# A fourth staging place for expert weights, earlier weight scales, and four tiles transposed by TensorE

## Chip, cores and metric

One core of one Trainium2 chip. The metric is the device time of one execution of the program in microseconds, as the median of the runs shown.

## What is computed

The input x has 32 x 64 rows of 512 numbers, 2048 tokens. Each batch row has a 64x64 matrix, looked up in a table by an index; the conditioned rows are x transformed by it. They are normalised (root mean square) and go to a mixture of 8 experts, of which each token uses two, and to one shared expert. x is added at the end.

```
xc = einsum('bct,bcd->bdt', x, cond_w[cond])
h = xc * rsqrt(mean(xc*xc) + 1e-6) * rms_weight
probs = softmax(h @ router_w);  topv, topi = top_k(probs, 2);  topv /= sum(topv)
expert(h, e) = (silu(h @ w_gate[e]) * (h @ w_up[e])) @ w_down[e]
out = x + sum_k topv[k] * expert(h, topi[k]) + shared_expert(h)
```

D is 512, the inner width F is 256. All large products are made in three parts of f16 (high and low halves of both operands), so each weight is scaled by a power of two and split into a high half (by ScalarE) and a low half (by VectorE).

## The kernel before

The tokens lie in 16 tiles of 128. The program is written out by hand: each engine has its own list, and the engines meet only at semaphores.

**First phase.** For b = 0 to 7 two tiles are conditioned on TensorE (`condition`, L1120), squared and normalised on ScalarE (L976, L982, the high half of h), and VectorE makes the low half (`h_low`, L687). SP then issues one DMA transpose for each tile (`turn_h`, L405) into hT, and TensorE computes the router's logits of tiles that lie transposed (`route`, L1128). Pairs of tiles for the block-diagonal matrices are laid by VectorE in `bd` (L682). Beside this the shared expert's weights are split: VectorE's `gate_up_low(0, c)` follows tiles 10 to 13, `down_low(0)` ends its list (L761 to L778). TensorE's list of the phase is L1263 to L1273; then comes `gate_up(0)`.

**Steps.** 55 steps t follow, one tile of 128 rows each. Steps 0 to 7 are the shared expert on tiles 0 to 7, steps 8 to 46 are routed (each works for one expert on gathered rows), 47 to 54 are the shared expert on tiles 8 to 15. In step t TensorE runs `gate_up(t)` (L1146, 12 matmuls), `fold` and `spread` of an expert if they are due, `down(t-2)` (L1190), `transpose_a(t-1)`, and for every second routed step `turn_rows(t+2)` (L1167, eight transposes of gathered rows that ScalarE lifts out in L1038). ScalarE runs `silu_gate(t)`, due work on weights, `take_y(t-2)`, `scale_rows(t)`, `a_high(t-1)`, further due work on weights. VectorE runs `gated(t)`, due work, `a_low(t-1)`, further due work.

**Experts' order and tables.** After step 1 VectorE chooses the experts (`choose`, L786, which waits for all 16 tiles' logits), `order_experts` sorts them by load and releases the weight loads; steps 2 to 5 make the tables of rows (`invert` on TensorE, `slot_tables` and `step_tables` on VectorE).

**Preparation of expert n.** The weights (1.5 MB in three DMAs) are loaded by SP (`load_expert`, L391) into one of three places of `stage`, place n % 3; expert n has to wait until expert n-3 is split. Then come `weight_sums` (ScalarE, two of 1.04 us) and `down_max` (VectorE), `fold` (TensorE transposes the maxima), `widest` (VectorE), `spread` (TensorE), `weight_scale` (VectorE), and the halves: `gate_up_high` and `down_high` on ScalarE, `gate_up_low` and `down_low` on VectorE. The functions at L281 to L307 give the step in which each is due: `need(n)` is the first step that can use expert n, 8 + 4(n-1). For expert 1 before: sums in step 4, fold in 5, scale in 6, halves in 6 and 7, `down_low` in 8. For expert 2: sums in 5 and 6, fold in 7, scale in 8. Expert 3: sums in 7 and 8, fold in 10. `gate_up(8)` waits for expert 1's low halves (L1157).

Expert 4's load stands in SP's list in step 10, behind the DMA transpose of step 12's rows. `h` (6 slots) holds tiles 10 to 15 until they are stored in `h_rows`; then its first slots hold `one_hot_row` and its last the step tables (`late`). POOL gathers the rows of step t+4 (`gather`, L577) and scatters the results.

## Time and profile before

| | |
|---|---|
| three runs | 348.25, 346.06, 344.63 us; median 346.06 |
| the profiled execution | 345.71 us, span from first to last instruction 344.0 us |
| busy share of the span | TensorE 82%, VectorE 65%, ScalarE 57%, GpSimd 40% |
| mean granted TensorE clock | 0.925 of full speed |
| DMA | 70.68 MB, 205 GB/s on average |

Times in rows are microseconds from the span's start. PE is TensorE, PEld its weight loads, DVE VectorE, ACT ScalarE, POOL GpSimd, SPq SyncE's queue of DMA issues. A bracket at a row's end tells how long the engine had been idle and who released it ("issue": nothing that the profile shows). The granted clock is 1.00 at 2.4 GHz and 0.50 at 1.2 GHz.

### The profile page before, as it was taken

The numbers are of one execution on the slowest core, as the hardware profiler recorded it, in microseconds if no ns is written. First come the engines' busy times: TensorE is split into PE (matmuls) and PEld (weight loads), VectorE is DVE, ScalarE is ACT, GpSimd is POOL, SyncE is SP. The second block draws the span as 40 slices with busy tenths as digits, with TensorE's granted clock in tenths as the row PEclk, the third lists the DMA queues.
The fourth block names the chain that finished last, engine by engine and source line by source line (L and its number), as shares of the span: only waits on it lengthen the run. The fifth ranks groups of instructions, "written<-read, shape, count | busy, mean of one in ns | idle before, by whom it ended". The sixth has DMA issues, their size and how long they took to land.

```text
span 344.0 us, 5883 instructions
## 1 busy us (share of the span) xinstructions
PE 281.5 (82%) x1570; PEld 142.7 (41%) x1570; DVE 223.2 (65%) x655; ACT 195.2 (57%) x377; POOL 138.2 (40%) x149
## 2 busy tenths in 40 slices
PE   1569597767468877999999989999999999999350
PEld 0224444324123433555555545555555555544110
DVE  4257747888933865677778767776533334458896
ACT  1387925262653637888888868767555544344600
POOL 4786200233320624344545425444444322108640
PEclk9987879989869998999999999999999999999755
DMA  6999999393640497958586675555577697399945
GB/s 223 350 224 166 151 211 393 128 381 134 156 120 2 120 276 142 274 134 268 150 238 220 168 258 152 125 151 141 141 249 229 200 252 135 89 362 374 365 158 210
DMA packets 71838, 70.68 MB, mean 205 GB/s; under 512 B 50682, under 2 KB 50682, under 8 KB 71808
## 3 DMA queue, kind: packets, MB, share of 16 engines
q1 hardware_dynamic: 65056, 53.00, 55.0%
q0 software_dynamic: 6752, 17.31, 16.1%
q8 instruction: 15, 0.25, 0.3%
q14 instruction: 15, 0.12, 0.1%
HBM read 41.72 MB, written 20.71 MB: 181 GB/s over the span
## 4 chain that ended last, share of the span: by engine, by line
PE 42%; DVE 28%; ACT 11%; issue 10%; DMA 5%; POOL 2%; SPq 1%; ACTq 0%; DVEq 0%; POOLq 0%
PE pG L1162 23%; PE pY L1205 13%; DVE stage L921 4%; DVE a L881 3%; DVE amax L884 3%; DMA stage<-in_L_ffn_w_down_dram 2%; ACT aT L1032 2%; PE pT L1187 2%; ACT W L1002 2%; PE pL L1177 2%; DMA cw<-in_L_cond_weights_dram,cond_idx 1%; DVE mx L701 1%; ACT silu L1018 1%; POOL cw L529 1%; DVE r L888 1%
## 5 line engine op out<-in xcount | busy, mean ns | idle before, releaser
L1162 PE MATMUL pG<-W,ring 128*128 (+1 forms) x564 | 132.1, 385 | 3.4 <-issue 3.4
L1205 PE MATMUL pY<-W,aT 128*128 (+1 forms) x330 | 85.4, 397 | 19.5 <-DVE aT L898 18.9
L1162 PEld LDWEIGHTS pG<-W,ring 128*128 128x128 f16 x564 | 55.4, 100 | 61.5 <-issue 7.1
L592 POOL DMA_INDIRECT y_rows<-y,to_rows x39 | 39.5, 1013 | 94.6 <-ACT y L1049 94.6
L1205 PEld LDWEIGHTS pY<-W,aT 128*128 128x128 f16 x330 | 31.8, 100 | 60.1 <-DVE aT L898 14.7
L585 POOL DMA_INDIRECT ring<-h_rows,from_rows x39 | 43.2, 1107 | 19.2 <-issue 19.2
L898 DVE TENSOR_TENSOR aT<-pT,aT 128x256 f16<-128x256 f32 x55 | 23.3, 424 | 42.4 <-ACT aT L1032 41.7
L1049 ACT ACTIVATE y<-pY,y_scale 128x512 f32<-128x512 f32 x47 | 32.2, 685 | 31.0 <-PE pY L1205 30.9
L1025 ACT ACTIVATE a_scaled<-a,r 128x256 f32<-128x256 f32 x55 | 27.6, 503 | 28.0 <-DVE r L888 27.1
L881 DVE SCALAR_TENSOR_TENSOR a<-pG,h,silu 128x256 f32<-128x256 f32 x39 | 18.8, 481 | 27.5 <-ACT silu L1018 27.4
L1018 ACT ACTIVATE silu<-pG,h 128x256 f32<-128x256 f32 x39 | 18.4, 472 | 25.2 <-PE pG L1162 25.2
L743 DVE SCALAR_TENSOR_TENSOR W<-stage,row_scl,W 128x512 f16<-128x512 f32 x36 | 26.7, 750 | 6.1 <-ACT W L1002 6.1
L1002 ACT ACTIVATE W<-stage,row_scl 128x512 f16<-128x512 f32 x36 | 25.4, 716 | 4.9 <-DVE row_scl L728 4.9
L996 ACT ACTIVATE W<-stage 128x1024 f16<-128x1024 f32 x18 | 18.9, 1050 | 14.3 <-DMA stage<-in_L_ffn_w_down_dram 9.8
L575 POOL TENSOR_TENSOR y<-y,W 128x512 f32<-128x512 f32 x8 | 10.1, 1262 | 39.9 <-ACT y L1049 39.7
L1187 PEld LDWEIGHTS pT<-ident,a_scaled 128*128 128x128 f32 x110 | 21.8, 198 | 9.0 <-issue 1.9
L1162 PE MATMUL pG<-W 128*128 128x512 f16 x96 | 24.5, 409 | 0.6 <-DVE W L743 0.6
L884 DVE TENSOR_REDUCE amax<-a 128x1 f32<-128x256 f32 x55 | 23.1, 420 | 1.9
L606 POOL TENSOR_TENSOR W<-W 128x512 f32<-128x512 f32 x12 | 17.6, 1491 | 15.8 <-ACT W L1076 15.8
L1187 PE MATMUL pT<-ident,a_scaled 128*128 128x128 f32 x110 | 22.5, 287 | 0.0
L1032 ACT ACTIVATE aT<-pT 128x256 f16<-128x256 f32 x55 | 20.2, 368 | 1.9 <-PE pT L1187 1.9
L1038 ACT ACTIVATE ring<-pL 128x1024 f16<-128x1024 f16 x19 | 19.4, 1019 | 0.0
(179 smaller groups left out, 320.3 us busy)
## 6 DMA issues: line engine op xcount, KB each, us to landing
W<-y_rows SPq DMA_DIRECT2D x16, 512.0 KB, 8.3
W<-in_x_dram SPq DMA_DIRECT2D x8, 512.0 KB, 4.6
stage<-in_L_ffn_w_gate_dram SPq DMA_DIRECT2D x8, 512.0 KB, 4.4
stage<-in_L_ffn_w_up_dram SPq DMA_DIRECT2D x8, 512.0 KB, 5.6
stage<-in_L_ffn_w_down_dram SPq DMA_DIRECT2D x8, 512.0 KB, 7.3
out_dram<-stage SPq DMA_DIRECT2D x16, 256.0 KB, 2.0
h_rows<-W SPq DMA_DIRECT2D x5, 512.0 KB, 6.2
base<-y SPq DMA_DIRECT2D x8, 256.0 KB, 4.1
```

Of the source, the lines that this page charges most:

```text
L585: g_.indirect_dma_start(out=rows[:, s, :], out_offset=None, in_=h_rows, in_offset=IndirectOffsetOnAxis(ap=from_rows[:, t - R0:t - R0 + 1], ...
L592: g_.indirect_dma_start(out=y_rows, out_offset=IndirectOffsetOnAxis(ap=to_rows[:, t - R0:t - R0 + 1], axis=0), in_=y[:, t % RING, :], in_o ...
L743: ins = v.scalar_tensor_tensor(gu_chunk(W[:, n, 1, 0:GU], c), gu_chunk(stage[:, n % ST, 0:GU], c), row_scl[:, n % 2, c:c + 1], gu_chunk(W[ ...
L881: v.scalar_tensor_tensor(a[:, k, :], pG[k][:, F:2 * F], gate_scale(t), silu[:, k, :], ALU.mult, ALU.mult).then_inc(a_ready, 1)
L884: v.tensor_reduce(amax[:, k:k + 1], a[:, k, :], AX.X, ALU.max, apply_absolute_value=True).then_inc(row_scales, 1)
L1002: sc.activation(gu_chunk(W[:, n, 0, 0:GU], c), gu_chunk(stage[:, n % ST, 0:GU], c), ACT.Copy, scale=row_scl[:, n % 2, c:c + 1]).then_inc(g ...
L1025: sc.activation(a_scaled[:, t % 2, :], a[:, t % 2, :], ACT.Copy, scale=r[:, t:t + 1]).then_inc(as_ready, 1)
L1032: sc.activation(aT[:, t % 2, 0, :], a_bank(t), ACT.Copy).then_inc(ahi_ready, 1)
L1049: sc.activation(y[:, s, :], pY[t % 2][:, :], ACT.Copy, scale=y_scale[:, t:t + 1]).then_inc(y_ready, 1)
L1162: ins = t_.matmul(pG[t % 2][:, :].rearrange("p (m f) -> p m f", m=2), rows_of(t)[:, u * DC + c, :], gu_chunk(W[:, e, w, 0:GU], c), start=( ...
L1187: ins = t_.transpose(a_bank(t)[:, c * P:(c + 1) * P], chunks[:, c, :], ident[:, :])
L1205: ins = t_.matmul(pY[t % 2][:, :], aT[:, t % 2, u, c * P:(c + 1) * P], W[:, e, w, GU + c * D:GU + (c + 1) * D], start=(c == 0 and m == 0), ...
```

## The change

Six parts.

1. A fourth staging place. `stage3` lies over slots 2 to 5 of `h` and the two slots behind it, which now hold `bd`. Expert 4 goes there, and is loaded by SP in step 5, ahead of the transpose of step 8's rows, as soon as `invert` is done. Experts 5 to 8 take the places 1, 2, 0, 3 and are loaded when expert n-4 is split, four steps earlier than before. The last loads (`load_sums`) are four steps earlier too. Tiles 14 and 15 lie in slots 0 and 1 now, where `late` is.
2. Expert 1: the scale (`spread` and `weight_scale`) comes in step 5, the step of its fold, at the end of TensorE's list and behind `step_tables` on VectorE; all four parts of the high and low halves come in step 6, `down_low` in step 7.
3. Experts 2 and 3: expert 2's sums come in steps 6 and 7, its fold in 8, scale and first halves in 9, later halves in 10. Expert 3's sums come in 8 and 9; its fold stays in 10.
4. For expert 2, not 1, the first two `gate_up_high` stand behind `a_high` in ScalarE's list.
5. Tiles 9, 11, 13 and 15 of h are transposed by TensorE (`cross`, eight transposes into `pT`), and VectorE copies them to hT (`lift_cross`); SP issues no DMA transpose for them. `cross` of a tile waits for the lift of the one before.
6. `y_scale` is computed with a tensor_scalar in place of a tensor_tensor; `store_h` waits for its tiles itself.

In the diff, every `stage[:, n % ST, ...]` becomes `staged(n)[...]` and every `stage_loaded[n % ST]` becomes `stage_loaded[slot_of(n)]` in the functions on weights; these lines are left out, as is SP's `if not crossed_by_pe(i)` ahead of `turn_h(i)` and h_tile's new slot, `h[:, (i - HE + 2) % HL]`.

```diff
-        h = sb("h", [P, HL, 2 * D], F16)
-        one_hot_row = h[:, :, :].rearrange("p s d -> p (s d)")[:, 0:TOP * NT * P].rearrange("p (m s) -> p m s", s=P)
+        h_and_bd = sb("h_and_bd", [P, HL + 2, 2 * D], F16)
+        h = h_and_bd[:, 0:HL, :]
+        bd = h_and_bd[:, HL:HL + 2, :].rearrange("p s d -> p (s d)").bitcast(F32).rearrange("p (k t) -> p k t", t=P)
+        stage3 = h_and_bd[:, 2:HL + 2, :].rearrange("p s d -> p (s d)").bitcast(F32)
+        one_hot_row = h_and_bd[:, 2:HL, :].rearrange("p s d -> p (s d)")[:, 0:TOP * NT * P].rearrange("p (m s) -> p m s", s=P)
         ring = sb("ring", [P, 2, RING, 2 * D], F16)
...
         expert = sb("expert", [P, NR], I32)
-        late = h[:, 4:HL, :].rearrange("p s d -> p (s d)").bitcast(F32)
...
+        pCross = pT[:, :].bitcast(F16).rearrange("p (c t) -> p c t", t=P)
...
         routed = sem("routed")
-        stage_loaded = [sem(f"stage_loaded{s}") for s in range(ST)]
...
+        def slot_of(n):
+            return (0, 1, 2, 0, 3)[n] if n < 5 else slot_of(n - ST - 1)
         def loads_of(n):
-            return n // ST + (1 if n % ST else 0)
+            return 1 if n < 5 else 2
+        def staged(n):
+            return stage[:, slot_of(n), :] if slot_of(n) < ST else stage3
         def need(n):
...
-            return (4, 5)[n - 1] + m * (n - 1) if n < 3 else need(n) - 9 + m
+            return (4, 6)[n - 1] + m * (n - 1) if n < 3 else need(n) - (8 if n == 3 else 9) + m
         def fold_at(n):
-            return (5, 7)[n - 1] if n < 3 else need(n) - 6
+            return (5, 8)[n - 1] if n < 3 else need(n) - 6
+        def scale_at(n):
+            return fold_at(n) + (n > 1)
         def high_at(n, c):
-            return 6 + c // 2 if n == 1 else need(n) - 4 + (c + 1) // 2
+            return 6 if n == 1 else 9 + c // 2 if n == 2 else need(n) - 4 + (c + 1) // 2
         def low_at(n, c):
-            return 6 + (c + 2) // 3 if n == 1 else high_at(n, c)
+            return high_at(n, c)
         def down_low_at(n):
             return sum(not turned_by_pe(u) for u in range(R0, t + 1) if u % RING == t % RING)
+        def crossed_by_pe(i):
+            return i in (9, 11, 13, 15)
+        def crossed(i):
+            return (i - 7) // 2
         def scales_of(t):
...
+        def down_scale(t):
+            return step_scale[:, scales_of(t) - 1, 1, t - R0:t - R0 + 1] if routed_step(t) else unscale[:, 1, 0:1]
...
-                s = n % ST
-                if n >= ST:
-                    sp.wait_ge(gu_lo_ready, n - ST + 1)
-                    sp.wait_ge(dn_lo_ready, n - ST + 1)
+                s = slot_of(n)
+                if n == 3:
+                    sp.wait_ge(gu_lo_ready, 1)
+                    sp.wait_ge(dn_lo_ready, 1)
+                if n == 4:
+                    sp.wait_ge(cond_done, NT)
+                    sp.wait_ge(inverse_ready, 1)
+                if n > 4:
+                    sp.wait_ge(gu_lo_ready, n - ST)
+                    sp.wait_ge(dn_lo_ready, n - ST)
+                part = staged(n).rearrange("p (o w) -> p o w", o=1)
                 e = bass.ds(sp.value_load(order_i[0:1, n - 1:n], min_val=0, max_val=E - 1), 1)
                 gate = w_gate.rearrange("e (p c) f -> p e (c f)", c=DC)[:, e, :]
                 up = w_up.rearrange("e (p c) f -> p e (c f)", c=DC)[:, e, :]
                 down = w_down.rearrange("e (p c) d -> p e (c d)", c=FC)[:, e, :]
-                sp.dma_start(stage[:, s:s + 1, 0:DC * F], gate).then_inc(stage_loaded[s], 16)
-                sp.dma_start(stage[:, s:s + 1, DC * F:GU], up).then_inc(stage_loaded[s], 16)
-                sp.dma_start(stage[:, s:s + 1, GU:WE], down).then_inc(stage_loaded[s], 16)
+                sp.dma_start(part[:, :, 0:DC * F], gate).then_inc(stage_loaded[s], 16)
+                sp.dma_start(part[:, :, DC * F:GU], up).then_inc(stage_loaded[s], 16)
+                sp.dma_start(part[:, :, GU:WE], down).then_inc(stage_loaded[s], 16)
...
-                source = h_early[:, 2 * b:2 * b + 2, :] if 2 * b < HE else h[:, 2 * b - HE:2 * b - HE + 2, :]
+                sp.wait_ge(h_ready, 2 * b + 2)
+                source = h_early[:, 2 * b:2 * b + 2, :] if 2 * b < HE else h[:, (2 * b - HE + 2) % HL:(2 * b - HE + 2) % HL + 2, :]
...
                 if g == 0:
-                    sp.wait_ge(gu_lo_ready, NE)
-                    sp.wait_ge(dn_lo_ready, NE)
+                    sp.wait_ge(gu_lo_ready, NE - 1)
+                    sp.wait_ge(dn_lo_ready, NE - 1)
...
                         load_y(i)
+                if t + 3 == R0:
+                    load_expert(4)
                 if R0 <= t + 3 < N and not turned_by_pe(t + 3):
                     turn_rows(t + 3)
-                for n in range(ST + 1, NE):
-                    if t == down_low_at(n - ST) + 2:
+                for n in range(5, NE):
+                    if t == down_low_at(n - ST - 1) + 2:
                         load_expert(n)
                 for g in range(4):
-                    if t == down_low_at(E) + 2 + 2 * g:
+                    if t == down_low_at(E - 1) + 2 + 2 * g:
                         load_sums(g)
                 if 0 <= t - 3 < R0:
                     store_base(t - 3)
...
             diagonals(2)
+            def lift_cross(i):
+                dve.wait_ge(h_crossed, crossed(i))
+                v.tensor_copy(hT[:, i], pCross).then_inc(h_turned[i], 16)
             for b in range(NP):
+                if crossed_by_pe(2 * b - 3):
+                    lift_cross(2 * b - 3)
                 for i in (2 * b, 2 * b + 1):
                     h_low(i)
                 if b + 3 < NP:
...
                     gate_up_low(0, 3)
+            lift_cross(2 * NP - 3)
+            lift_cross(2 * NP - 1)
             down_low(0)
...
                 v.reciprocal(r[:, one], q[:, one]).then_inc(row_scales, 1)
-                if not routed_step(t):
-                    v.tensor_tensor(y_scale[:, one], q[:, one], unscale[:, 1, 0:1], ALU.mult).then_inc(row_scales, 1)
-                else:
-                    u = slice(t - R0, t - R0 + 1)
-                    v.tensor_tensor(y_scale[:, one], q[:, one], step_scale[:, scales_of(t) - 1, 1, u], ALU.mult).then_inc(row_scales, 1)
+                v.tensor_scalar(y_scale[:, one], q[:, one], down_scale(t), None, ALU.mult).then_inc(row_scales, 1)
...
                     if t == fold_at(n):
                         widest(n)
-                    if t == fold_at(n) + 1:
+                    if n > 1 and t == scale_at(n):
                         weight_scale(n)
...
+                if t == scale_at(1):
+                    weight_scale(1)
                 for n in range(1, NE):
...
                         weight_sums(n, 0)
-                    if n > 1 and t == high_at(n, 0):
+                    if n != 2 and t == high_at(n, 0):
                         gate_up_high(n, 0)
-                    if n > 1 and t == high_at(n, 1):
+                    if n != 2 and t == high_at(n, 1):
                         gate_up_high(n, 1)
...
                         weight_sums(n, 1)
-                    if n == 1 and t == high_at(n, 0):
+                    if n == 2 and t == high_at(n, 0):
                         gate_up_high(n, 0)
-                    if n == 1 and t == high_at(n, 1):
+                    if n == 2 and t == high_at(n, 1):
                         gate_up_high(n, 1)
...
+            def cross(i):
+                pe.wait_ge(h_ready, i + 1)
+                if crossed(i) == 1:
+                    pe.wait_ge(ident_ready, 1)
+                    pe.wait_ge(wscale_ready, 1)
+                else:
+                    pe.wait_ge(h_turned[i - 2], 16)
+                for c in range(2 * DC):
+                    ins = t_.transpose(pCross[:, c, :], h_tile(i)[:, c * P:(c + 1) * P], ident16[:, :])
+                ins.then_inc(h_crossed, 1)
             def route(i):
...
                     spread(0)
+                if crossed_by_pe(2 * b - 3):
+                    cross(2 * b - 3)
                 if b >= 4:
                     route_pair(b - 4)
+            cross(2 * NP - 3)
             route_pair(4)
+            cross(2 * NP - 1)
             route_pair(5)
             e = [0] * (N + 1)
...
                     if t == fold_at(n):
                         fold(n)
-                    if t == fold_at(n) + 1:
+                    if n > 1 and t == scale_at(n):
                         spread(n)
...
                 if 1 <= t <= N:
                     transpose_a(t - 1)
+                if t == scale_at(1):
+                    spread(1)
                 if turned_by_pe(t + 2):
                     turn_rows(t + 2)
```

## Rows read from the trace of the kernel before

**Rows 1.** Stretches of the span: us, busy of each engine, TensorE clock, DMA share, GB/s.

```profile
43.40:93.00 49.60, 36.22 (x253) 18.05 (x253) 39.44 (x112) 20.25 (x41) 11.79 (x9) 0.91 0.77 241
93.00:139.00 46.00, 35.08 (x165) 17.30 (x166) 26.44 (x85) 25.01 (x47) 15.10 (x13) 0.87 0.55 128
139.00:206.00 67.00, 65.98 (x365) 34.41 (x362) 50.01 (x168) 53.52 (x99) 30.42 (x29) 1.00 0.72 216
```

**Rows 2.** Waits of TensorE, whole span: us in total, times, longest.

```profile
PE pY L1205 <- DVE aT L898: 18.9, 8, 4.5
...
PE pC L1249 <- DVE mx L701: 4.0, 1, 4.0
```

**Rows 3.** Timeline, TensorE: the first gate and up product.

```profile
43.47 4.41 PE L1162 MATMUL pG<-W 128*128 128x512 f16 x12 [0.60 <-DVE W L743]
```

**Rows 4.** Timeline: eight transposes at either clock, and three operations of VectorE.

```profile
31.64 0.46 DVE L685 COPY bd<-cw 64x128 f32<-64x128 f32 x2
...
54.13 0.34 DVE L790 TENSOR_SCALAR logits<-pL,router_unscale 128x128 f32<-128x128 f32 x1
...
54.83 0.29 DVE L792 TENSOR_TENSOR cw<-logits,red 128x128 f32<-128x128 f32 x1
...
97.01 1.06 PE L1177 MATMUL pL<-ident,ring 128*128 128x128 f16 x8
...
113.61 0.61 PE L1177 MATMUL pL<-ident,ring 128*128 128x128 f16 x8
```

**Rows 5.** Timeline, VectorE, first phase: start, us, what.

```profile
38.48 1.40 DVE L743 SCALAR_TENSOR_TENSOR W<-stage,row_scl,W 128x512 f16<-128x512 f32 x2
...
40.68 1.41 DVE L690 SCALAR_TENSOR_TENSOR h<-pC,rstd,h 128x512 f16<-128x512 f32 x2 [0.80 <-ACT h L982]
...
43.33 1.40 DVE L690 SCALAR_TENSOR_TENSOR h<-pY,rstd,h 128x512 f16<-128x512 f32 x2
```

**Rows 6.** Timeline, VectorE, steps 5 to 7.

```profile
86.50 0.47 DVE L841 TENSOR_TENSOR h<-position,iota_e 128x312 f32<-128x312 f32 x1
...
88.31 0.15 DVE L718 TENSOR_SCALAR mxc<-pC 128x1 f32<-128x1 f32 x1
...
91.77 1.21 DVE L701 TENSOR_REDUCE mx<-stage 128x1 f32<-128x1024 f32 x1
```

**Rows 7.** Timeline, ScalarE, step 6.

```profile
90.27 1.33 ACT L1002 ACTIVATE W<-stage,row_scl 128x512 f16<-128x512 f32 x2 [1.12 <-DVE row_scl L728]
...
91.51 1.04 ACT L996 ACTIVATE W<-stage 128x1024 f16<-128x1024 f32 x1
```

**Rows 8.** Timeline, TensorE, products of steps 7 to 14.

```profile
94.07 2.72 PE L1205 MATMUL pY<-W,aT 128*128 128x512 f16 x6 [0.62 <-issue]
...
101.46 4.43 PE L1162 MATMUL pG<-W,ring 128*128 x12 [3.39 <-issue]
...
107.66 2.75 PE L1162 MATMUL pG<-W,ring 128*128 x12
...
119.30 2.75 PE L1162 MATMUL pG<-W,ring 128*128 x12
...
133.50 3.79 PE L1162 MATMUL pG<-W,ring 128*128 x12
...
139.10 2.75 PE L1162 MATMUL pG<-W,ring 128*128 x12
```

**Rows 9.** Timeline: what waits for the weights of experts 4 and 8.

```profile
128.34 1.06 ACT L996 ACTIVATE W<-stage 128x1024 f16<-128x1024 f32 x1 [4.74 <-DMA stage<-in_L_ffn_w_down_dram]
...
206.39 1.47 PE L1205 MATMUL pY<-W,aT 128*128 x6 [1.40 <-DVE aT L898]
```

**Rows 10.** DMA issues of 82:84 and of 122:123, us to landing.

```profile
ring<-h_rows,from_rows POOLq DMA_INDIRECT x1, 3.5
...
ring<-h_rows,from_rows POOLq DMA_INDIRECT x1, 11.6
```

**Rows 11.** DMA issues of the whole span, us to landing.

```profile
ring<-ring SPq DMA_TRANSPOSE x20, 3.5
```

More of the change, by code:

```diff
@@ L175, in adaln_moe_kernel @@
         expert = sb("expert", [P, NR], I32)
-        late = h[:, 4:HL, :].rearrange("p s d -> p (s d)").bitcast(F32)
+        late = h[:, 0:2, :].rearrange("p s d -> p (s d)").bitcast(F32)
         is_at = late[:, 0:E * NR].rearrange("p (e t) -> p e t", t=NR)
@@ L228, in adaln_moe_kernel @@
         routed = sem("routed")
-        stage_loaded = [sem(f"stage_loaded{s}") for s in range(ST)]
+        stage_loaded = [sem(f"stage_loaded{s}") for s in range(ST + 1)]
         wsum_ready = sem("wsum_ready")
@@ L467, in _ @@
             for i in range(NT):
-                turn_h(i)
+                if not crossed_by_pe(i):
+                    turn_h(i)
             for b in range(HE // 2, NP):
@@ L1007, in down_high @@
                 act.wait_ge(wscale_ready, n + 1)
-                sc.activation(W[:, n, 0, GU:WE], stage[:, n % ST, GU:WE], ACT.Copy, scale=scl[:, n % 2, 1:2]).then_inc(dn_hi_ready, 1)
+                sc.activation(W[:, n, 0, GU:WE], staged(n)[:, GU:WE], ACT.Copy, scale=scl[:, n % 2, 1:2]).then_inc(dn_hi_ready, 1)
             def silu_gate(t):
```

18 lines of the change are left out of this document (9 added, 9 removed).

## The prediction

> **What bounds the kernel now.** I read the stretches of the span first, then the waits, then the timeline around the first and the last instruction of each edited step. From 139 to 206 us TensorE is busy 65.98 of 67.00 us at full clock: there nothing but its own work counts. From 43.4 to 93 it is busy 36.2 of 49.6 us while VectorE has 39.4, and from 93 to 139 it is busy 35.1 of 46.0 us, at a mean clock of 0.87 [rows 1]. The reader is to see that the time to be won lies in these two stretches, in waits and in matmuls at the lower clock. By waits, TensorE stands 18.9 us in all before `down` for `a_low`, and 4.0 us once before expert 2's fold for `down_max` [rows 2]. All steps up to 13 form one chain: the first product, choice of experts, order, loads, tables, expert 1, so a delay of the first product goes through to the end.
>
> **Part 5, transposes by TensorE.** Before, `gate_up(0)` starts at 43.47, released by VectorE's last `gate_up_low(0)`, not by a transpose [rows 3]. So the four DMA transposes saved are worth nothing there. What is added lies on the path: in TensorE's list `cross(15)` stands ahead of `gate_up(0)`, and it waits for the lift of tile 13, which stands in VectorE's list behind `h_low(15)`.
> Price of a lift (1024 f16 elements from PSUM): the trace has none on VectorE. For 128 elements a tensor_scalar from PSUM takes 0.34 us and a tensor_tensor 0.29, and two copies of 128 elements take 0.46, 0.23 each [rows 4]. An element costs 1.03 ns: 1.21 us for 1024 against 0.29 for 128 [rows 4, 6]. A copy that is 0.06 us below the tensor_tensor saves the time of some 64 of 128 elements, so copies seem to take two at a time from SBUF. If a lift does so too, it takes 0.34 us and 384 more element times, 0.74 us; at one element at a time 0.34 us and 896 more, 1.27 us. I take 0.75, because its bytes are those of 512 f32 elements, of which `h_low` takes 0.70 (a pair 1.40) [rows 5]; both ends are kept.
> The Trainium skill (VectorE: DVE Perf Modes, Why PSUM operands drop a tier) says that an operand in PSUM allows two 16-bit elements a cycle, but only one fp32. By its table of cycles, 120 + 512, a lift would be an estimated 0.66 us; the 0.34 us of the f32 row from PSUM neither supports nor denies it.
> Walk: VectorE reaches the lift of tile 9 at 39.80 (38.48 and two of 0.66) and is free until 40.68, when ScalarE's half of tile 12 is there [rows 5]; this lift is hidden (at 1.27 it costs 0.3). The lift of tile 11 delays `h_low(14)` from 43.33 to 44.0; both parts of tile 15 end at 45.4. Lift of 13 until 46.1. `cross(15)`: eight transposes, 0.61 us at full clock or 1.06 at half [rows 4], the next can start at 46.9; then the 24 small router matmuls, 0.6. `gate_up(0)` starts at 47.5: **4.0 us late**. With lifts of 1.27 it would be 5.5; with crosses at full clock and cheap lifts 3.5; if TensorE, busy since 46.1, is at full clock earlier within `gate_up(0)` (4.41 us, against 2.75 for a warm one [rows 3, 8]), up to 0.8 comes back: 2.7. Its cover, VectorE's slack, is gone behind tile 14, so nothing hides it later; VectorE is the bound until step 5.
>
> **Part 2 and 3, steps 5 to 11.** Times now are in the clock of before, without the 4.0. In step 5 `spread(1)` waits on TensorE for `widest(1)`, and behind it stands only `gate_up(6)`, late by 0.7 us, which is idle time later. VectorE ends `step_tables` at 86.97 and now runs the scale at once instead of `gated(6)`, which took it to 88.31; from there to ScalarE's start on the scale at 90.27 are 1.96 us [rows 6, 7]. So ScalarE can start at 88.95. It has a price: ScalarE's two high halves (1.33) and expert 2's first sum (1.04) [rows 7] stand ahead of `take_y(4)`, `scale_rows(6)` and `a_high(5)`, which ends at 92.7 instead of 89.1. `a_low(5)` ends at 93.1 and `down(5)` starts at 93.15; before it started at 94.07, behind expert 2's fold [rows 8], which is no longer there. It is cold as before (2.72). VectorE's four low halves of 0.66 run from 93.05 to 95.7. TensorE comes out of `down(5)`, `transpose_a` and `turn_rows(9)` at **96.85**, when expert 1 is ready: `gate_up(8)` starts there instead of at 101.46, and its idle 3.39 [rows 8] goes. Gain 4.6 us.
> What is late next: `fold(2)` in step 8 waits for `down_max(2)` (1.21 [rows 6]), which follows `a_low(6)` (98.2) and `down_low(1)`: 100.6. `down(6)` 1.5 us and `transpose_a` follow, `gate_up(9)` starts at 102.35 (107.66 before): 5.3. Step 9 has only a `spread` more: 2.75 + 0.3 + 1.5 + 0.4, so `gate_up(10)` starts at 107.3. In step 10 a new wait: `down_max(3)` comes behind the scale of expert 2 (until 109.25), `a_low(8)` and two low halves, and ends at 112.15, while `gate_up(10)` ends at 110.05. TensorE stands 2.1 us at `fold(3)`. `gate_up(11)`: 114.0 instead of 119.30 [rows 8], 5.3. `gate_up(12)`: 119.2.
>
> **Part 1, the fourth place.** Expert 4's sum waited 4.74 us for its weights, and through `take_y` and `a_high` TensorE's `down(10)` too; the clock fell, and `gate_up(13)` took 3.79 instead of 2.75 us [rows 8, 9]. Now the load is issued at 80.5, after `invert`, and needed at 117.9. From `gate_up(14)` at 139.10 to `down` of step 28 at 206.39 a step takes 4.5 us on average [rows 8, 9], and steps 12 and 13 have the same kinds of work. So `gate_up(14)` starts at 119.2 + 9.1 = 128.3 instead of 139.10. **Gain to there 10.8 us.** At the end of expert 8's quarter the same wait stood once more on the path, 1.40 us on TensorE [rows 9]. It goes too: **12.2**. The loads issued earlier cost issue time on SP (some 2 us each) ahead of transposes that have over 5 us to spare; `load_sums` and the steps from 37 on are off the path. Part 6: one operation for another of the same size, nothing.
>
> **Sum.** 345.71 + 4.0 - 12.2 = 337.5 for the profiled execution. It was 0.35 below the median, so 337.9 us; minus 8.2, or 2.4%.
>
> **Rivals.**
> (a) *Backlog takes the gain of steps 5 to 8.* The high halves of expert 1 stand ahead of `a_high(5)`, and one late semaphore there holds ScalarE, VectorE and TensorE in turn; then only the two waits for weights go (4.3 + 1.5 of slow matmuls + 1.4 = 7.2), and against the 4.0 remain 3.2: 342.8. For it: ScalarE already stood before the scale (it started on it when VectorE was done), and VectorE is busy 39.4 of 49.6 us in that stretch [rows 1]. Against: I count 0.9 us of gain at `down(5)` even so.
> (b) *The load gets in the way of the gathers.* Beside expert 4's load a gather took 11.6 us to land, the one at 82.7 took 3.5 [rows 10]. The load stands now right before the latter. Its rows must be transposed (3.5 us [rows 11]) before 96.85: 82.7 + 11.6 + 3.5 = 97.8, and the chain behind it and the cold restart cost 1 to 3 us: 340.5. Against: with the 3.5 us of before the rows lie ready at 89.7, 7 us early, so only the worst case of the trace decides.
> (c) *Slower: the clock doesn't come back.* New idle times stand at 89.5 (3.6 us), 99.6 (1.0) and 110 (2.1). At 1.2 GHz the twelve matmuls of a step take 5.1 instead of 2.6 us and `down` 2.7 instead of 1.5, 3.7 us a step in all. From three slow steps on the gain of 8.2 is eaten; with six (8 to 13) it is 22 us less about 8 of waits that they fill: 351.5. For it: `down(5)` (2.72) and `gate_up(8)` (4.43) were slow after such idle times, and the stretch has a clock of 0.87 [rows 1, 8]. Against: 4.43 and not 5.1 shows that the clock rose within `gate_up(8)`, and `gate_up(9)` took 2.75 [rows 8].
> (d) *The transposes cost more than one lift and one cross.* With lifts of 1.27 and crosses at half clock, 5.5 instead of 4.0: 339.4. This is in the likeliest one's own range.
> (e) *The exchange of transposes pays.* If `gate_up(0)` hangs on landings more than its one wait shows, part 5 costs nothing or gives the 0.60 us of idle before it [rows 3]: 337.9 - 4.0 - 0.6 = 333.3.
> The Trainium skill (VectorE: DVE Perf Modes, The three transpose paths) has a TensorE transpose of 128x128 at 390 ns and a DMA one at 1309 ns, by which the exchange would be a gain. The row's wait ends with VectorE's halves and not with a DMA [rows 3]; it does not bear on the durations.
>
> **How the numbers follow.** Forecast (with d) 0.55, its own range 334 to 341. (a) 0.18, (b) 0.12, (c) 0.06, (e) 0.04, nothing gained for reasons unseen 0.05. The range reaches up to (a) and down to (e): 333.0 to 343.5. A measurement of this kernel can tell some 1%, 3.5 us, from no change: faster than 342.6 are the forecast, (b), (e) and a third of (a), 0.77; within 1% two thirds of (a) and half of the unseen, 0.15; slower 0.08.
>
> **What would show it.** First product at about 47.5 in the profile after (43.47 before), with `cross(15)` waiting for VectorE: right for part 5; at or below 44, wrong. `gate_up(8)` starting about 0.6 us earlier than 101.46 in absolute time (4.0 late, 4.6 won) with no idle before it; `fold(3)` with some 2 us of wait; no wait of `weight_sums` for a DMA after step 5; `gate_up(14)` at 132.3. If the start at step 8 is later than 104, (a) or (b); if products behind step 9 take over 4 us each, (c).

## The result, and the profile after

The changed kernel takes 342.62 us (median of 20 runs) where the kernel before took 345.61 in the runs beside it: ratio 0.992, 95% interval 0.9896 to 0.9945. The forecast was a gain of 8.2 us; 3.0 came. The profiled execution took 342.24 us (its span is 340.5), 3.5 us less than the 345.71 of before: 4.7 us short of the forecast. In the experiments ratios are compared, since the kernel before itself came out at 345.6 to 347.0 us beside different runs. A ratio is formed from the fast runs alone, so it is not exactly the quotient of the two medians.

First the three stretches of the span, with the bounds moved to where the steps now lie (us, busy of PE, PEld, DVE, ACT and POOL, TensorE clock, DMA share, GB/s):

```profile
43.40:96.00 52.60, 40.85 (x317) 21.94 (x317) 36.97 (x112) 18.04 (x36) 9.52 (x8) 0.84 0.68 233
96.00:136.00 40.00, 32.50 (x159) 16.33 (x160) 28.78 (x85) 26.64 (x51) 17.07 (x15) 0.91 0.62 159
136.00:206.00 70.00, 69.68 (x386) 36.62 (x384) 54.21 (x178) 57.11 (x105) 31.29 (x31) 1.00 0.65 196
```

The last is as full as before [rows 1], and a little fuller: 69.68 of 70.00 us, the wait before `down` of step 28 is gone. In the middle one TensorE still stands 7.5 of 40 us. Its waits from 43 to 206 us name what is new there:

```profile
PE pY L1263 <- DVE aT L942: 4.8, 4, 2.3
PE pC L1307 <- DVE mx L740: 3.1, 1, 3.1
PE pT L1183 <- DVE W L803: 2.7, 2, 2.3
...
PE pC L1307 <- ACT W L1042: 1.2, 1, 1.2
```

L1307 is `fold`, L740 `down_max`, L1042 `weight_sums`, L1183 `cross`, L803 the lift. A fold waits for both of the former; for the one at 104.73 the view names ScalarE, but VectorE's `down_max(2)` is what ends last, by its row:

```profile
103.41 1.21 DVE L740 TENSOR_REDUCE mx<-stage 128x1 f32<-128x1024 f32 x1
```

It ends at 104.62, and the sum was done by 103.8. The timeline of TensorE shows the first phase (start, us, line, operation, idle before it). L1193 is `route`, the router's small matmuls:

```profile
46.22 1.01 PE L1183 MATMUL pT<-ident,h_and_bd 128*128 128x128 f16 x8 [0.32 <-DVE W L803]
47.02 0.82 PE L1193 MATMUL pL<-router,W 128*128 128x8 f16 x24
```

and behind them `gate_up(0)` starts at 47.70 (before: 43.47 [rows 3]). Then the same engine from `down(5)` in step 7 to step 14. L1220 is `gate_up`, L1263 `down`:

```profile
97.09 1.75 PE L1263 MATMUL pY<-W,aT 128*128 128x512 f16 x6 [2.31 <-DVE aT L942]
...
100.00 3.51 PE L1220 MATMUL pG<-W,ring 128*128 x12
104.73 0.27 PE L1307 MATMUL pC<-ident,mx 128*3 128x128 f32 x1 [1.22 <-ACT W L1042]
105.94 1.46 PE L1263 MATMUL pY<-W,aT 128*128 128x512 f16 x6 [0.95 <-issue]
...
107.46 2.75 PE L1220 MATMUL pG<-W,ring 128*128 x12
...
112.44 2.75 PE L1220 MATMUL pG<-W,ring 128*128 x12
118.32 0.27 PE L1307 MATMUL pC<-ident,mx 128*3 128x128 f32 x1 [3.13 <-DVE mx L740]
119.22 2.74 PE L1263 MATMUL pY<-W,aT 128*128 x6 [0.63 <-issue]
...
122.11 2.75 PE L1220 MATMUL pG<-W,ring 128*128 x12
...
136.41 2.75 PE L1220 MATMUL pG<-W,ring 128*128 x12
```

The reader is to see that `gate_up(8)` starts 1.5 us before 101.46 [rows 8], without idle time, and that this lead doesn't grow. `gate_up(11)` comes at 122.11, 2.8 us *later* than before (119.30), and `gate_up(14)` at 136.41, 2.7 us earlier than 139.10 [rows 8]. Between 112.44 and 122.11 one wait, one idle time that the profile puts down to no other engine ("issue"; I call it a pause of TensorE's sequencer), and one `down` at half clock follow each other: the granted clock is 0.50 from 119.3 to 121.9, and 1.00 from 104.0 to 107.4, around the `down` of step 8. The table sets the starts of `gate_up` beside the forecast (absolute times: the text's times plus its 4.0).

| us | before | forecast | after | after less forecast |
|---|---|---|---|---|
| `gate_up(0)` | 43.47 | 47.5 | 47.70 | +0.2 |
| `gate_up(8)` | 101.46 | 100.85 | 100.00 | -0.9 |
| `gate_up(9)` | 107.66 | 106.35 | 107.46 | +1.1 |
| `gate_up(10)` | 114.06 | 111.3 | 112.44 | +1.1 |
| `gate_up(11)` | 119.30 | 118.0 | 122.11 | +4.1 |
| `gate_up(14)` | 139.10 | 132.3 | 136.41 | +4.1 |

All of the 4.1 arises from step 8 to step 10, at or behind the two folds. The lead of 0.9 at `gate_up(8)` is used up by the wait before `fold(2)`, whose end VectorE sets.

### The profile page after: what moved, and what is told of

Same layout as the page of the kernel before. It is cut to its first block, busy times and chain, and to the rows that moved or that the text cites. A ratio compares the mean times of both kernels' runs of the same rounds, so it can differ in the third digit from the quotient of the medians.

```text
span 340.5 us, 5956 instructions
## 1 busy us (share of the span) xinstructions
PE 283.5 (83%) x1602; PEld 145.2 (43%) x1602; DVE 226.2 (66%) x659; ACT 194.8 (57%) x377; POOL 136.8 (40%) x149
## 4 chain that ended last, share of the span: by engine, by line
PE 52%; DVE 22%; issue 10%; ACT 8%; POOL 6%; DMA 1%; ACTq 0%; DVEq 0%; POOLq 0%
PE pG L1220 29%; PE pY L1263 16%; POOL cw L568 5%; DVE stage L965 4%; PE pT L1245 2%; DVE a L929 2%; DVE amax L932 2%; PE pL L1235 2%; DVE W L782 2%; ACT aT L1078 2%; ACT W L1048 1%; DVE h_and_bd L901 1%; DVE stage L963 1%; DMA cond_i<-in_itok_B_dram 1%; POOL rstd L579 1%
## 5 line engine op out<-in xcount | busy, mean ns | idle before, releaser
L1220 PE MATMUL pG<-W,ring 128*128 (+1 forms) x564 | 130.2, 381 | 0.0
L1263 PE MATMUL pY<-W,aT 128*128 (+1 forms) x330 | 85.7, 399 | 13.4 <-DVE aT L942 11.6
L1220 PEld LDWEIGHTS pG<-W,ring 128*128 128x128 f16 x564 | 54.8, 99 | 56.5 <-issue 0.9
L1263 PEld LDWEIGHTS pY<-W,aT 128*128 128x128 f16 x330 | 31.9, 100 | 54.7 <-DVE aT L942 13.3
L624 POOL DMA_INDIRECT ring<-h_rows,from_rows x39 | 41.5, 1063 | 19.2 <-issue 19.0
L929 DVE SCALAR_TENSOR_TENSOR a<-pG,h_and_bd,silu 128x256 f32<-128x256 f32 x39 | 18.7, 481 | 23.3 <-ACT silu L1064 23.2
L1064 ACT ACTIVATE silu<-pG,h_and_bd 128x256 f32<-128x256 f32 x39 | 18.4, 471 | 23.3 <-PE pG L1220 23.3
L1220 PE MATMUL pG<-W 128*128 128x512 f16 x96 | 25.0, 416 | 0.0
L782 DVE SCALAR_TENSOR_TENSOR W<-stage,row_scl,W 128x512 f16<-128x512 f32 x28 | 20.5, 751 | 3.3 <-ACT W L1048 3.3
L1245 PE MATMUL pT<-ident,a_scaled 128*128 128x128 f32 x110 | 22.4, 286 | 0.0
L1048 ACT ACTIVATE W<-stage,row_scl 128x512 f16<-128x512 f32 x28 | 19.4, 714 | 3.0 <-DVE row_scl L767 3.0
L1064 ACT ACTIVATE silu<-pG,unscale 128x256 f32<-128x256 f32 x16 | 7.5, 469 | 21.7 <-PE pG L1220 21.7
```

Source lines behind the costliest of these rows:

```text
L624: g_.indirect_dma_start(out=rows[:, s, :], out_offset=None, in_=h_rows, in_offset=IndirectOffsetOnAxis(ap=from_rows[:, t - R0:t - R0 + 1], ...
L782: ins = v.scalar_tensor_tensor(gu_chunk(W[:, n, 1, 0:GU], c), gu_chunk(staged(n)[:, 0:GU], c), row_scl[:, n % 2, c:c + 1], gu_chunk(W[:, n ...
L929: v.scalar_tensor_tensor(a[:, k, :], pG[k][:, F:2 * F], gate_scale(t), silu[:, k, :], ALU.mult, ALU.mult).then_inc(a_ready, 1)
L1064: sc.activation(silu[:, k, :], pG[k][:, 0:F], ACT.Silu, scale=gate_scale(t)).then_inc(silu_ready, 1)
L1220: ins = t_.matmul(pG[t % 2][:, :].rearrange("p (m f) -> p m f", m=2), rows_of(t)[:, u * DC + c, :], gu_chunk(W[:, e, w, 0:GU], c), start=( ...
L1245: ins = t_.transpose(a_bank(t)[:, c * P:(c + 1) * P], chunks[:, c, :], ident[:, :])
```

## Experiments

My theory was that TensorE's list makes the loss: the folds wait for maxima that come late, and `down`, `transpose_a` and the next product stand behind them. Rivals were the crosses' price, a backlog of VectorE and ScalarE whatever TensorE's order, the clock alone, and GpSimd's adds in VectorE's way.

**The crosses.** First taken out of the kernel after, then put alone into the kernel before:

```diff
 def crossed_by_pe(i):
-    return i in (9, 11, 13, 15)
+    return False
...
-lift_cross(2 * NP - 3)
-lift_cross(2 * NP - 1)
...
-cross(2 * NP - 3)
-cross(2 * NP - 1)
```

> The changed kernel with part 5 taken back: all 16 tiles of h go by DMA transpose again, no cross and no lift. Theory (the crosses lie on the path): gate_up(0) starts at 43.5 us again instead of 47.70, everything behind it is 4 us earlier, time 4 us below the changed kernel, ratio to the kernel before 0.981. Rival (the start is late, but slack behind it takes it up, or the DMA transposes were worth as much): within 1 us of the changed kernel, ratio 0.99 to 0.995.

Measured: 339.05 us, ratio 0.9802 (0.9741 to 0.9863). `gate_up(0)` starts at 43.76 and `gate_up(8)` at 96.02, 4.0 us earlier than after. At `gate_up(14)` (134.57) 1.8 us are left of it. The timeline of TensorE, step 8, shows where the rest went:

```profile
96.02 2.76 PE L1218 MATMUL pG<-W,ring 128*128 x12 [0.77 <-issue]
100.75 0.27 PE L1305 MATMUL pC<-ident,mx 128*3 128x128 f32 x1 [1.96 <-ACT W L1040]
101.97 2.72 PE L1261 MATMUL pY<-W,aT 128*128 128x512 f16 x6 [0.96 <-issue]
```

The product is shorter and the wait for the maxima of expert 2 longer; `down(6)` then runs at half clock, 2.72 instead of 1.46 us. `gate_up(9)`, at 104.92, is 2.5 us ahead of the kernel after. Another 1.2 us are lost where `gate_up(11)` takes 3.95 instead of 2.75 us. These are the clocks of one execution, though: over all runs the ratio is 1.2 points below the 0.992 of the kernel after, with intervals apart, some 4 us, as the theory had it (0.981).

The second, the other way round: `cross`, `lift_cross` and `h_crossed` of the change added to the kernel before, with the wait of `store_h` for its tiles (part 6).

> The kernel before with part 5 alone: tiles 9, 11, 13, 15 by TensorE and VectorE. Theory: 4 us slower than before, ratio 1.011 to 1.012, gate_up(0) at 47.7. Rival: no change, ratio 0.998 to 1.002.

Measured: 350.96 us, ratio 1.0154 (1.0093 to 1.0215): by itself this part of the change costs 5.3 us (3.2 to 7.4). `gate_up(0)` starts at 47.97, 4.5 us later than before; `gate_up(8)` at 105.99, also 4.5. Nothing on the way there absorbs the delay.

**The place of expert 3's sums.** The change moved them from steps 7 and 8 to 8 and 9. Here both stand in step 8, and `down_max(3)`, which follows the second, with them:

```diff
 def sums_at(n, m):
-    return (4, 6)[n - 1] + m * (n - 1) if n < 3 else need(n) - (8 if n == 3 else 9) + m
+    return (4, 6)[n - 1] + m * (n - 1) if n < 3 else (R0 if n == 3 else need(n) - 9 + m)
```

> The changed kernel with both sums of expert 3 and its down_max in step 8, where VectorE is light, instead of steps 8 and 9. Theory (the wait of fold(3) in step 10, 3.13 us, and the slow products behind it, take what the forecast missed): fold(3) waits for nothing, down(8) takes 1.5 us instead of 2.74, gate_up(11) starts 3.5 to 4.8 us earlier than 122.11, time 3.5 to 4.5 us below the changed kernel, ratio 0.980. Rival (steps 9 to 12 are bound by the sum of work on VectorE and ScalarE): the wait moves to a_low or to the next step and the time stays within 1 us, ratio 0.99.

Measured: 338.21 us, ratio 0.981 (0.9747 to 0.9873), apart from the 0.9896 to 0.9945 of the kernel after. TensorE in step 10:

```profile
112.37 2.75 PE L1220 MATMUL pG<-W,ring 128*128 x12
114.96 0.27 PE L1307 MATMUL pC<-ident,mx 128*3 128x128 f32 x1
115.80 1.47 PE L1263 MATMUL pY<-W,aT 128*128 x6 [0.57 <-DVE aT L942]
...
117.33 2.75 PE L1220 MATMUL pG<-W,ring 128*128 x12
```

`gate_up(10)` starts as in the kernel after (112.37 against 112.44). The wait of the fold and the slow `down` are gone, in the place of the pause stand 0.57 us for `a_low`, and `gate_up(11)` comes 4.8 us earlier. 0.9 of that go to a new wait of 1.38 us before `down` at 126.43; `gate_up(14)` is at 132.52, where the forecast had 132.3. Both edits together (no crosses, and this):

> Both edits: no crosses, and expert 3's sums in step 8. Theory: the two gains are in different stretches and add up, 8 us below the changed kernel, ratio 0.968 to 0.970, with gate_up(14) at about 128 us. Rival of backlog: 4 us at most, ratio 0.98.

Measured: 336.10 us, ratio 0.9713 (0.9653 to 0.9773), near the theory by time; `gate_up(14)`, at 130.90, is 2.9 us later than it had. What stays is step 8: the fold waits 1.97 us, 1.14 us pass behind it, and `down(6)` takes 2.72 us. (As above it is `down_max(2)` that ends last, at 101.35, 0.1 us before the fold; a later expectation calls it ScalarE's sum.)

**The fourth place and the schedule, each alone**, both without crosses. For the place alone:

```diff
-            return (4, 6)[n - 1] + m * (n - 1) if n < 3 else need(n) - (8 if n == 3 else 9) + m
+            return (4, 5)[n - 1] + m * (n - 1) if n < 3 else need(n) - 9 + m
...
-            return (5, 8)[n - 1] if n < 3 else need(n) - 6
+            return (5, 7)[n - 1] if n < 3 else need(n) - 6
...
-            return fold_at(n) + (n > 1)
+            return fold_at(n) + 1
```

and the places of `spread(1)` and `weight_scale(1)`, `high_at`, `low_at` and the order of ScalarE's list as in the kernel before. `y_scale` stays a tensor_scalar in this kernel, other than the expectation says.

> The kernel before with the fourth staging place alone (the scale, the folds and the sums in the steps of before, y_scale as before, all transposes of h by DMA). Theory, from steps 11 to 14 of the profiles before (119.30 to 139.10, 19.8 us) and after (122.11 to 136.41, 14.3 us): the place is worth 5.5 us there and some 0.9 at the end of expert 8's quarter, so 339.2 us, ratio 0.981; gate_up(11) starts at 119.3 as before and gate_up(14) at 133.6. Rival: the place counts only together with the moved scale and sums, as expert 3's sums and fold then become what is late; then gate_up(14) comes at 137 or later and the time is 343 or more.

Measured: 341.62 us, ratio 0.9863 (0.9826 to 0.9899). From `gate_up(11)` (121.30) to `gate_up(14)` (136.01) 14.7 us pass instead of 19.8. The theory's 0.981 lies a little outside of the interval. The profiled execution reached step 11 2.0 us late: `gate_up(3)` took 4.44 us where the kernel before has 2.75, and `gate_up(8)` 5.30 instead of 4.43. That is one execution's clock, and does not explain the ratio. By time the kernel lies midway between theory and rival (343 us or more). The trace decides for the theory: it has 14.3 us for this stretch, and `gate_up(14)` did not come at 137 or later.

For the schedule alone the places go back to three:

```diff
 def staged(n):
-    return stage[:, slot_of(n), :] if slot_of(n) < ST else stage3
+    return stage[:, n % ST, :]
...
-    if t + 3 == R0:
-        load_expert(4)
```

> The kernel after with three staging places as before and with the crosses taken out: only the moved scale, folds, sums and high halves, and y_scale. Theory: what this part wins at gate_up(8) (96.0 as with no crosses, 5.4 us before 101.46) is mostly lost in step 10 behind fold(3), gate_up(11) starts at 119.5 as in the kernel before, and expert 4's load, which can't start before expert 1 is ready (some 5 us earlier than before), ends some 2 to 5 us earlier: gate_up(14) 136 to 139, time 342.5 to 345.5, ratio 0.99 to 1.0. Rival, by my prediction: the moved schedule keeps 5.3 us at step 11, gate_up(11) 114.0 and time 340.3.

Measured: 341.19 us, ratio 0.9865 (0.9817 to 0.9912). The time lies between the two expectations and decides for neither: the interval holds the rival's ratio and the near end of the theory's (0.99). `gate_up(11)` at 118.48 is near the theory (119.5) and not the forecast (114.0), but `gate_up(14)` came at 132.88, not 136 to 139. On SyncE the last transpose of rows ahead of expert 4's load and the load's issue, then the sums that use it, and the one wait for weights that is left (ScalarE, TensorE):

```profile
108.86 1.25 SPq L457 DMA_TRANSPOSE ring<-ring  x1
...
111.42 0.35 SPq L430 DMA_DIRECT2D stage<-in_L_ffn_w_gate_dram  x1
```

```profile
122.33 1.05 ACT L1032 ACTIVATE W<-stage 128x1024 f16<-128x1024 f32 x1
...
200.66 1.47 PE L1253 MATMUL pY<-W,aT 128*128 x6 [1.35 <-DVE aT L932]
```

Now the kernel before, VectorE's last half of expert 1 (`down_low`) and then SyncE:

```profile
111.94 1.39 DVE L752 SCALAR_TENSOR_TENSOR W<-stage,scl,W 128x1024 f16<-128x1024 f32 x1
```

```profile
115.85 1.25 SPq L427 DMA_TRANSPOSE ring<-ring  x1
...
118.91 0.35 SPq L401 DMA_DIRECT2D stage<-in_L_ffn_w_gate_dram  x1
```

With three places the load has to wait until expert 1's place is free, but that is not what sets its time: the place is free at 113.33 in the kernel before, and at 99.60 here (L783). The load stands in SyncE's list behind the transpose of step 12's rows, which is issued at 115.85 and 108.86. (The expectations of this and of the last experiment give "expert 1 is ready" as the reason.) The schedule brings step 12's rows forward, the issue moves from 118.91 to 111.42, and the sums of expert 4 find their weights: their wait of 4.74 us [rows 9] is gone without a fourth place. Place and schedule bought the same wait. Each alone, with `y_scale` as in the kernel after, gives 1.4%, both together (the first experiment) 2.0%, not 2.8%. Whether it would be enough, with three places, to put the load ahead of that transpose was not tried.

**Part 6 undone.**

```diff
-v.tensor_scalar(y_scale[:, one], q[:, one], down_scale(t), None, ALU.mult)
+v.tensor_tensor(y_scale[:, one], q[:, one], down_scale(t), ALU.mult)
```

> The kernel after with y_scale once more by tensor_tensor (0.14 us beside 0.20 for the tensor_scalar, 48 times). Theory: where TensorE is full a VectorE operation of this size is covered, so no more than 0.3 us changes: 342.3 to 342.6. Rival: from step 16 on each step is longer by 0.05 us through it (TensorE took 104.4 us from gate_up(12) to the end's steps against 104.9), and undone it gives 1 us or more back: at or below 341.6.

Measured: 342.25 us, ratio 0.9886 (0.9847 to 0.9925). The time can't tell the two apart. The trace can: from `gate_up(14)` to `gate_up(29)` it takes 67.65 us (139.98 to 207.63), the kernel after 67.91 (136.41 to 204.32). That is 0.26 us, as the theory has it; the other kernels with crosses and a tensor_scalar take 67.87 to 67.90.

This run shows too how far one profiled execution can be trusted. It took 345.40 us, 3 us above its median, `down(6)` took 2.72 us and `gate_up(11)` 3.98, where the kernel after has 1.46 and 2.75, and `gate_up(11)` starts 3.0 us later than there, at 125.11. An edit of 0.05 us a step explains none of that. Starts are therefore read here together with the length of each product and `down` before them.

**The clock held.** Ten matmuls more in the idle time ahead of `fold(3)`:

```diff
+if n == 3 and t == fold_at(n):
+    for _ in range(10):
+        t_.matmul(pC[1][:, :], W[:, 0, 0, 0:P], W[:, 0, 0, 0:D], start=True, stop=True)
 if t == fold_at(n):
     fold(n)
```

> The kernel after with ten more matmuls (128x512, into a free bank, never read) on TensorE ahead of fold(3) in step 10, which fill most of the 3.13 us of its wait. Theory: of the 4.1 us that my prediction missed in step 10, 1.2 is down(8) at half clock; with TensorE kept busy fold(3) still ends at about 118.6, but down(8) takes 1.5 instead of 2.74 us, gate_up(11) starts at 120.8 instead of 122.1, and the time is 341.3. Rival: down(8) is slow by a wait of its own, or the clock falls for the idle time of steps 8 and 9: then down(8) stays at 2.7 and the time at 342.6 or, as the matmuls delay fold(3), above it.

Measured: 342.33 us, ratio 0.9887 (0.9833 to 0.9941), which holds both expectations. TensorE in step 10:

```profile
112.61 2.75 PE L1220 MATMUL pG<-W,ring 128*128 x12
115.20 2.32 PE L1344 MATMUL pC<-W 128*128 128x512 f16 x10
118.49 0.27 PE L1307 MATMUL pC<-ident,mx 128*3 128x128 f32 x1 [0.97 <-issue]
119.36 1.47 PE L1263 MATMUL pY<-W,aT 128*128 x6 [0.61 <-issue]
...
120.89 2.75 PE L1220 MATMUL pG<-W,ring 128*128 x12
```

The fold stands where it stood (118.3 before the edit), `down(8)` takes 1.47 instead of 2.74 us, and `gate_up(11)` comes at 120.89, expected 120.8. The granted clock from 119.4 to 120.8 is 1.00, where the kernel after has 0.50 behind its fold. So 1.3 us of the loss is the clock that falls in the wait, by the trace of one execution; the rest stays.

**GpSimd's add in VectorE's way.** The add of x runs on 8 of 512 columns, so this kernel leaves most of x out of the rows of tiles 0 to 7:

```diff
-g_.tensor_tensor(one, one, x_all[:, t, :], ALU.add)
+g_.tensor_tensor(one[:, 0:8], one[:, 0:8], x_all[:, t, 0:8], ALU.add)
```

> The kernel after with GpSimd's add of x in tiles 0 to 7 on 8 of 512 columns (it leaves out most of x in these rows of the output). Theory: the 1.04 us of one small VectorE operation of expert 2's scale (0.17 us for expert 1) comes from GpSimd's add of 1.26 us beside it, and delays expert 3's down_max and fold(3) by 0.87 us: with the add cut the operation takes 0.17 us, fold(3) starts 0.9 us earlier behind gate_up(10), and the time falls by 0.5 to 1 us, ratio 0.990. Rival: the operation waits for something else (TensorE's write to the same bank, ScalarE) and still takes 1.0 us; no change.

Measured: 340.59 us (four runs), ratio 0.9853 (0.9791 to 0.9914); the interval overlaps that of the kernel after and holds the expected 0.990, so the time alone decides nothing. First the kernel after, GpSimd and VectorE, then the same VectorE operation here:

```profile
112.74 1.26 POOL L614 TENSOR_TENSOR y<-y,W 128x512 f32<-128x512 f32 x1 [2.10 <-ACT y L1095]
...
112.99 1.04 DVE L762 TENSOR_SCALAR pw<-mxc 128x2 uint32<-128x2 uint32 x1
```

```profile
112.31 0.17 DVE L762 TENSOR_SCALAR pw<-mxc 128x2 uint32<-128x2 uint32 x1
```

The 0.87 us are gone. From the start of `gate_up(10)` to that of `fold(3)` it takes 5.15 us (111.77 to 116.92), where the kernel after takes 5.88: 0.73 us come back. `down(8)` is still at half clock (2.74 us). By the trace this rival is a real but small part of the loss.

**The fold's place in TensorE's list.** From expert 2 on it goes behind `transpose_a`:

```diff
     for n in range(1, NE):
-        if t == fold_at(n):
+        if n == 1 and t == fold_at(n):
             fold(n)
...
     if 1 <= t <= N:
         transpose_a(t - 1)
+    for n in range(2, NE):
+        if t == fold_at(n):
+            fold(n)
```

> The kernel after with each fold from expert 2 on put behind transpose_a in TensorE's list of its step, and nothing else moved. Theory: what was lost in step 10 isn't work but the place of fold(3) in TensorE's list: its maxima come 3.1 us after gate_up(10), and down(8), transpose_a(9) and gate_up(11) stand behind it. With it behind them down(8) runs at once and at full clock (1.5 us), so does down(6) in step 8, and fold(3) waits at most 1.5 us: gate_up(11) starts 3 to 4.5 us earlier than 122.1, the time is 338 to 339, ratio 0.98. Rival: VectorE's and ScalarE's backlog sets step 10 whatever TensorE's list says (the late maxima delay a_low(9) and scale_rows too): gate_up(11) stays at 121 or later and the time at 342.

Measured: 336.98 us, ratio 0.9744 (0.9694 to 0.9794), more than the theory had. TensorE in steps 8 and 10:

```profile
101.38 3.58 PE L1220 MATMUL pG<-W,ring 128*128 x12
104.80 1.46 PE L1263 MATMUL pY<-W,aT 128*128 128x512 f16 x6
106.09 0.39 PE L1245 MATMUL pT<-ident,a_scaled 128*128 128x128 f32 x2
106.32 0.27 PE L1307 MATMUL pC<-ident,mx 128*3 128x128 f32 x1
...
114.82 1.47 PE L1263 MATMUL pY<-W,aT 128*128 x6 [0.67 <-DVE aT L942]
116.12 0.39 PE L1245 MATMUL pT<-ident,a_scaled 128*128 128x128 f32 x2
117.28 0.27 PE L1307 MATMUL pC<-ident,mx 128*3 128x128 f32 x1 [0.77 <-issue]
117.51 2.76 PE L1220 MATMUL pG<-W,ring 128*128 x12
```

This decides between order and backlog. Nothing on VectorE or ScalarE was moved, and even GpSimd's add still holds the same operation up (1.03 us). Yet `gate_up(11)` comes 4.6 us earlier, and no `down` of steps 8 and 10 is slow. From `gate_up(8)` to `gate_up(11)` it takes 16.1 us instead of 22.1 (forecast: 17.15). The rival, that VectorE's and ScalarE's backlog sets step 10 in any order, is out.

The same move, in the kernel without crosses and with expert 3's sums in step 8:

> The kernel of the fourth experiment (no crosses, expert 3's sums in step 8) with the same move of the folds. There fold(2) waits 1.97 us in step 8 for ScalarE's sum, 1.14 us pass behind it and down(6) runs at half clock (2.72 instead of 1.47). Theory: with the fold behind transpose_a these 4.3 us shrink to 1.5 or less; gate_up(9) starts near 102.5 instead of 105.78, the time is 333 us, ratio 0.963. Rival: what is won in step 8 is lost again behind a later wait (scale of expert 2, or a_low), as it was with the crosses taken out: 335.5 to 336.5, ratio 0.97.

Measured: 332.73 us, ratio 0.9631 (0.9582 to 0.968), by time as the theory had it. It has the lowest time of all the kernels here, well below before and after; its interval overlaps that of the kernel it was made from (0.9713). `gate_up(9)` follows `gate_up(8)` after 5.2 us (98.81 to 103.98), where it took 9.1 (96.73 to 105.78). And with three places in it:

> The kernel of the run with the folds behind (no crosses, expert 3's sums in step 8, folds behind transpose_a) with three staging places in place of four. Theory, from the schedule alone: there expert 4's load was issued at 111.4 instead of 118.9 us, because expert 1 was ready earlier, landed before its sums at 122.3, and the 4.7 us of wait were gone without the fourth place; only the 1.35 us before down(26), for expert 8's weights, stayed. So here the place is worth 1.35 us: 334.1 us, ratio 0.967. Rival: in the tighter schedule expert 4's sums (at 118.2 with four places) come before the load can land; ScalarE waits for it 2 to 5 us as in the kernel before, gate_up(13) starts that much later than 124.5: 336 to 339 us, ratio 0.973 or more.

Measured: 333.60 us, ratio 0.9664 (0.9615 to 0.9713). ScalarE's sums for expert 4, and TensorE at the end of expert 8's quarter:

```profile
117.25 1.06 ACT L1032 ACTIVATE W<-stage 128x1024 f16<-128x1024 f32 x1 [2.04 <-DMA stage<-in_L_ffn_w_down_dram]
...
193.86 1.47 PE L1253 MATMUL pY<-W,aT 128*128 x6 [1.15 <-DVE aT L932]
```

ScalarE did wait 2.04 us for the weights, as the rival had it, but it had most of that time to spare: from `gate_up(9)` to `gate_up(13)` it takes 20.9 us with three places and 20.6 with four. On TensorE that is 0.3 us, and 1.15 us for the last wait. The ratio is the theory's 0.967, but by time the two kernels can't be told apart: 0.9664 and 0.9631, with intervals that overlap.

## Why the prediction was wrong

**Part 5 came as forecast.** 4.0 us late at the first product was 4.2 (47.70), a lift at 0.75 us takes 0.69, the last `cross` waits for VectorE's lift and runs at half clock (1.01 us; granted 0.50 from 46.2 to 47.2). The trace agrees with the Trainium skill (VectorE: DVE Perf Modes, Why PSUM operands drop a tier) at 0.69 us for an estimated 0.66: two 16-bit elements at a time out of PSUM. The delay goes through to the end: the crosses alone cost 5.3 us (3.2 to 7.4), and out of the kernel after some 4 us by the ratios. In the one profiled execution without them only 1.8 us are left at step 14: a longer wait before `fold(2)` and a cold `down(6)` take 1.5 of the 4.0 in step 8, and a slow `gate_up(11)` more.

**Steps 5 to 8 came near, in part by luck.** ScalarE starts on expert 1's halves at 92.96 (forecast 92.95), `down(5)` starts at 97.09 for 97.15, `gate_up(8)` without idle time, at 100.00 for 100.85; `fold(2)` at 104.73 for 104.6, behind `down_max(2)`, which ends at 104.62. The clock was wrong twice on the way, and the two cancel: `down(5)` took 1.75 us and not the 2.72 of a cold one, `gate_up(8)` 3.51 and not 2.75.

**The step that failed is the one from `fold(2)` to `gate_up(11)`**, "In step 10 a new wait: ... TensorE stands 2.1 us at `fold(3)`. `gate_up(11)`: 114.0". The wait was named, at the right place and for the right engine. Its price was too low by 4.1 us. This is no chance of one execution: from `gate_up(8)` to `gate_up(11)` the forecast has 17.15 us, the kernel after 22.1, and the three other runs with the same lists in these steps (without crosses, the schedule alone, part 6 undone) 22.4 to 23.9. The rows add the price up:
- Behind each fold that waited stands a pause of the sequencer (0.95 and 0.63 us), which the forecast had at nothing. The first makes up most of the 1.1 us by which `gate_up(9)` and `gate_up(10)` are late. In TensorE's list the read of the next step's expert number into a register (`step_expert`) lies between fold and `down`. With the fold behind it no pause is seen at either place, and behind `fold(4)` in step 14, which waited for nothing (139.00), `down` follows at once (139.11). That the read is the pause was argued from the order of the list, not tried alone; the cause of the pause stays open. [rows 8] had such a pause before `down(5)`, 0.62 us, and I passed over it.
- The wait was 3.13 instead of 2.1 us; 0.87 of it is the VectorE operation that GpSimd's add held up.
- `down(8)` ran at half clock, 2.74 instead of 1.47 us. I had priced a cold `down` after the wait of step 7 and none after this one.

1.1 + 1.0 + 0.6 + 1.3 is 4.0 of the 4.1 us. Either of two single edits gives much of it back: the fold behind `transpose_a` 1.8% (by ratios, 0.992 to 0.9744), expert 3's second sum and `down_max` a step earlier 1.1%.

**Part 1: the sum was right, the attribution wrong.** From `gate_up(11)` to `gate_up(14)` forecast and measurement have 14.3 us. But I booked the 4.74 us of wait to the fourth place alone. The schedule removes it as well, since it brings expert 4's load forward by 7.5 us. Beside the schedule the place saves on TensorE the 1.15 to 1.35 us of wait at expert 8's quarter, near the 1.40 of [rows 9]; the times are too close to confirm so little.

**The end of expert 8's quarter** gave 0.9 us instead of 1.40 (from `gate_up(14)` to `gate_up(29)` 67.91 us for 68.82). 0.26 of the 0.5 go to part 6, priced at nothing: its tensor_scalar takes 0.19 us where the tensor_tensor took 0.14. The other 0.2 stay open.

**The rivals.** The time came out at that of (a), 342.8, by another way: no backlog took the gain of steps 5 to 8. (b) didn't come: `gate_up(8)` stood for no gather. Of (c) one piece came, the clock fell in single waits, but every product from step 9 on took 2.75 us (in two of the other profiled executions `gate_up(11)` took 3.95 and 3.98). (d) is out, with a lift at 0.69 us, and so is (e), with the first product at 47.70.

## What to carry to other kernels

An instruction that may wait belongs, in an in-order list, behind the work that is ready, above all a small one that only a later step needs: here that place is worth 1.8% in one kernel and 0.8% in another (there the intervals overlap). Price a wait on TensorE with all that follows it, the pause and the next matmuls at half clock: 3.1 us of wait came with 1.9 more. Where two edits remove the same wait, count it once, and see first what each does alone. And before a buffer is added so that a load can start earlier, look at what the load's issue waits for: here its place was free 5.6 and 11.8 us before, and it stood in a list behind something else.
